# Two heads to a bank for narrow score tiles and narrow maxima, value products and maxima placed by a table

### What does this kernel compute?

```python
scores = jnp.einsum('bhqd,bhkd->bhqk', q, k) / SCALE          # 16 heads of size 8
causal_mask = jnp.arange(seq)[None, :] > jnp.arange(seq)[:, None]
scores = jnp.where(causal_mask, jnp.float32(-1000000000000.0), scores)
probs = jax.nn.softmax(scores, axis=-1)
attn = jnp.einsum('bhqk,bhkd->bhqd', probs, v)
```

### Which lines change?

Units of 256 and 128 queries put two heads into one bank and take one exponential for both. Diagonal turns of 128 and 256 keys put both pairs of heads side by side, with one masking product and one maximum for both. Each pass thus has 40 score tiles and 22 turns, where it had 48 and 26. The turns, which a cost model spread over the slots, now stand in a table (unit, tile) -> turns; the value products, which came one unit late, stand in another, one to two units late. Within the second half the diagonal turns of a row come before the full ones. In the last pass what follows the values comes one unit later. The first feed-forward takes seven early turns in place of nine.

```diff
-HALF0 = [(0, p, i, 0) for i in range(TC) for p in range(PAIRS)]
-HALF1 = [(1, p, i, piece) for i in range(TC) for p in range(PAIRS) for piece in range(2)]
+BOTH = -1
+DIAGONAL = [(i, p) for i in range(TC) for p in ([BOTH] if 2 * (i + 1) * P <= CH else range(PAIRS))]
+HALF0 = [(0, p, i, 0) for i, p in DIAGONAL]
+HALF1 = [t for i in range(TC) for t in [(1, p, i, 1) for i1, p in DIAGONAL if i1 == i] + [(1, p, i, 0) for p in range(PAIRS)]]
 OLD = 2
 TURNS = HALF0[:OLD] + ["max1"] + HALF0[OLD:] + HALF1[:1] + ["max0"] + HALF1[1:]
...
-TURNS_AT = turns_at()
+TURNS_AT = {(0, 0): (0,), (0, 2): (1,), (1, 1): (2,), (1, 2): (3,), (1, 3): (4,), (3, 0): (5,), (3, 1): (6,),
+            (4, 1): (7,), (4, 3): (8, 9), (5, 1): (10,), (5, 3): (11,), (6, 2): (12,), (6, 3): (13,), (7, 1): (14,),
+            (7, 2): (15,), (8, 0): (16,), (8, 1): (17,), (8, 3): (18,), (9, 2): (19,), (9, 3): (20,), (11, 1): (21,)}
+VALUES_AT = {(0, 2): 10, (1, 0): 11, (3, 1): 0, (4, 1): 1, (5, 0): 2, (5, 3): 3, (6, 2): 4, (7, 1): 5, (8, 0): 6,
+             (9, 0): 7, (10, 0): 8, (11, 1): 9}
...
-HEADS = (0, 2, 1, 3)
+def tiles_of(u):
+
+    if 2 * unit_shape(*UNITS[u])[1] <= CH:
+        return [range(PAIRS), range(PAIRS, HQ)]
+    return [(0,), (2,), (1,), (3,)]
...
-                for place, h in enumerate(HEADS):
-                    i = U * HQ + place
+                for place, heads in enumerate(tiles_of(u)):
+                    i, h, n = tile_no(U, place), heads[0], len(heads)
                     act.wait_ge(st_psum, i + 1)
-                    act.activation(pr[:, U % NPB, h, 0:w], ps[:, st_bank(i), 0:w], ACT.Exp).then_inc(exp_done, 1)
-
-                if u == TC:
+                    act.activation(pr[:, U % NPB, h:h + n, 0:w],
+                                   ps[:, st_bank(i), 0:n * w].rearrange("k (h q) -> k h q", h=n), ACT.Exp)\
+                        .then_inc(exp_done, 1)
+
+                if u == TC + 1:
                     evac_o(2 * N)
-                if u == 0 and N:
+                if u == 1 and N:
                     evac_o(2 * N - 1)
...
-                for g in range(2):
-                    r = g * GROUP
-                    ins = pe.matmul(ps[:, banks[g], 0:w], Qs[r:r + ROWS, b, n, half, p, i * P:(i + 1) * P],
-                                    Ks[r:r + ROWS, b, n, piece, p, 0:w], start=True, stop=not diag)
+                heads = range(PAIRS) if pair == BOTH else (pair,)
+                for x, p in enumerate(heads):
+                    for g in range(2):
+                        r = g * GROUP
+                        ins = pe.matmul(ps[:, banks[g], x * w:(x + 1) * w],
+                                        Qs[r:r + ROWS, b, n, half, p, i * P:(i + 1) * P],
+                                        Ks[r:r + ROWS, b, n, piece, p, 0:w], start=x == 0, stop=not diag)
...
-            def scores_t(U, x):
+            def scores_t(U, x, heads):
...
-                ge(pe, exp_done, i + 1 - len(ST_BANKS if i < NLAST else LAST_BANKS))
+                ge(pe, exp_done, i + 1 - st_ring(i))
...
-                for x in range(HQ):
-                    scores_t(U, x)
-                    for k in TURNS_AT[u, x]:
+                for x, heads in enumerate(tiles_of(u)):
+                    scores_t(U, x, heads)
+                    for k in TURNS_AT.get((u, x), ()):
                         if N + 1 < NN or k == OLD:
                             a_turn(N + 1, k)
-                if U:
-                    pv(U - 1)
+                    if (u, x) in VALUES_AT:
+                        v = VALUES_AT[u, x]
+                        if v <= u or N:
+                            pv((N if v <= u else N - 1) * NU + v)
...
+            pv(NN * NU - 2)
             pv(NN * NU - 1)
```

More of the change, by code:

```diff
@@ L85, in turn_no @@
     return N * NTURN + k - (1 if N or k > OLD else 0)
[L88 to L108, removed]
-TURNS_AT = turns_at()
+TURNS_AT = {(0, 0): (0,), (0, 2): (1,), (1, 1): (2,), (1, 2): (3,), (1, 3): (4,), (3, 0): (5,), (3, 1): (6,),
[3 more added lines that the diff above has]
+             (9, 0): 7, (10, 0): 8, (11, 1): 9}
 EARLY = TURNS.index("max0")
 NPB = 3
-NLAST = ((NN - 1) * NU + 1) * HQ
 G_BANK, U_BANKS, C_BANK, EXTRA_BANK, Y_BANK, FRONT_BANK, SIDE_BANK = 0, (1, 2), 3, 4, 6, 5, 7
 O_BANK, A_BANKS, ST_BANKS = 0, ((1, 2), (3, 4)), (5, 6, 7)
-LAST_BANKS = (4, 6, 7, 5)
+LAST_EXTRA_BANK = 4
 PROJ_BANKS = (1, 2, 3)
@@ L124, with tile_no @@
 EARLY_BANKS = (4, 5)
-HEADS = (0, 2, 1, 3)
+def tiles_of(u):
+    if 2 * unit_shape(*UNITS[u])[1] <= CH:
+        return [range(PAIRS), range(PAIRS, HQ)]
+    return [(0,), (2,), (1,), (3,)]
+TILES = [(u, x, heads) for u in range(NU) for x, heads in enumerate(tiles_of(u))]
+NTILE = len(TILES)
+FIRST_TILE = [[v for v, x, heads in TILES].index(u) for u in range(NU)]
+def tile_no(U, x):
+    return U // NU * NTILE + FIRST_TILE[U % NU] + x
+NLAST = tile_no((NN - 1) * NU + 2, 0)
 def early_at():
-    places = [(2, 0), (2, 1), (3, 0), (4, 0), (5, 0), (6, 0), (7, 0), (8, 0), (9, 0)]
+    places = [(2, 0), (3, 0), (4, 0), (5, 0), (6, 0), (7, 0), (8, 0)]
     return dict(zip((((NCH - 1, f), half) for f, half in places), EARLY_KS, strict=True))
@@ L145, in st_bank, with st_ring @@
 def st_bank(i):
-    return ST_BANKS[i % len(ST_BANKS)] if i < NLAST else LAST_BANKS[(i - NLAST) % len(LAST_BANKS)]
+    if i < NLAST:
+        return ST_BANKS[i % len(ST_BANKS)]
+    place = (i - NLAST) % st_ring(i)
+    return st_bank(NLAST - len(ST_BANKS) + place - 1) if place else LAST_EXTRA_BANK
+def st_ring(i):
+    return len(ST_BANKS) + (i >= NLAST)
 def banks_of(a):
@@ L483, in _ @@
                 if unit_shape(cc, j)[2]:
-                    pool.wait_ge(exp_done, (U + 1) * HQ)
+                    pool.wait_ge(exp_done, tile_no(U + 1, 0))
                     v = pr[:, U % NPB, :, 0:P]
@@ L694, in _ @@
                 if N == NN - 1:
-                    if u == 3:
+                    if u == 4:
                         evac_atT(0, PROJ_BANKS[1])
-                    if u == 5:
+                    if u == 6:
                         second.norm(0)
-                    if u == 6:
+                    if u == 7:
                         second.evac_xT(0, FRONT_BANK2)
-                    if u == 7:
+                    if u == 8:
                         evac_atT(1, PROJ_BANKS[1])
-                    if u == 8:
+                    if u == 9:
                         second.evac_lgT(0, FRONT_BANK2)
-                for place, h in enumerate(HEADS):
-                    i = U * HQ + place
+                for place, heads in enumerate(tiles_of(u)):
+                    i, h, n = tile_no(U, place), heads[0], len(heads)
                     act.wait_ge(st_psum, i + 1)
-                    act.activation(pr[:, U % NPB, h, 0:w], ps[:, st_bank(i), 0:w], ACT.Exp).then_inc(exp_done, 1)
-                if u == TC:
+                    act.activation(pr[:, U % NPB, h:h + n, 0:w],
+                                   ps[:, st_bank(i), 0:n * w].rearrange("k (h q) -> k h q", h=n), ACT.Exp)\
+                        .then_inc(exp_done, 1)
+                if u == TC + 1:
                     evac_o(2 * N)
-                if u == 0 and N:
+                if u == 1 and N:
                     evac_o(2 * N - 1)
-                if N == NN - 1 and u == 9:
+                if N == NN - 1 and u == 10:
                     second.tanh(0)
@@ L888, in a_turn @@
                     return
-                half, p, i, piece = turn
+                half, pair, i, piece = turn
                 diag = half == piece
                 w = (i + 1) * P if diag else CH
-                for g in range(2):
-                    r = g * GROUP
-                    ins = pe.matmul(ps[:, banks[g], 0:w], Qs[r:r + ROWS, b, n, half, p, i * P:(i + 1) * P],
-                                    Ks[r:r + ROWS, b, n, piece, p, 0:w], start=True, stop=not diag)
+                heads = range(PAIRS) if pair == BOTH else (pair,)
[5 more added lines that the diff above has]
+                                        Ks[r:r + ROWS, b, n, piece, p, 0:w], start=x == 0, stop=not diag)
                 if diag:
@@ L899, in a_turn @@
                             r = g * GROUP
-                            ins = pe.matmul(ps[:, banks[g], i * P + x * GROUP:w], eye2[r:r + GROUP, x, :],
-                                            mask2[r:r + GROUP, x, x * GROUP:P], start=False, stop=x == 1)
+                            dst = ps[:, banks[g], 0:len(heads) * w].rearrange("q (h k) -> q h k", h=len(heads))
+                            moved = mask2[r:r + GROUP, x, x * GROUP:P].unsqueeze(1)\
+                                .broadcast_to([GROUP, len(heads), P - x * GROUP])
+                            ins = pe.matmul(dst[:, :, i * P + x * GROUP:w], eye2[r:r + GROUP, x, :], moved,
+                                            start=False, stop=x == 1)
                 ins.then_inc(a_psum, 1)
@@ L907, in early @@
                     a_turn(0, EARLY_AT[(c, f), half])
-            def scores_t(U, x):
```

(58 more changed lines are left out.)

### What did one profiled run look like?

The page is one execution under the profiler, slowest core; times in us unless marked ns, Lnnn a source line. Parts: engine busy times, 40 slices in busy tenths (PEclk is TensorE's granted clock), DMA queues, the critical chain, the costliest instruction groups (busy, mean ns, idle before and its releaser), DMA issues.

```text
span 506.0 us, 8865 instructions
## 1 busy us (share of the span) xinstructions
PE 450.6 (89%) x3192; PEld 243.8 (48%) x3192; DVE 375.1 (74%) x799; ACT 323.4 (64%) x689; POOL 185.4 (37%) x195
## 2 busy tenths in 40 slices
PE   1599999999967899898999899999888999999995
PEld 0376666666543333332333333333343777777773
DVE  2959767778777888888878888888735687676853
ACT  4355667564535687877866877778787646554542
POOL 6655545544471303031212212030312345454554
PEclk9889999999997799999979999999999999999999
DMA  8700000312723210202020020000000000000000
GB/s 253 178 1 12 1 2 0 126 42 83 247 91 123 88 41 3 85 2 85 3 84 1 10 77 3 2 2 2 3 1 0 2 0 3 1 22 21 2 21 21
DMA packets 21548, 22.01 MB, mean 43 GB/s; under 512 B 2944, under 2 KB 17152, under 8 KB 21504
## 3 DMA queue, kind: packets, MB, share of 16 engines
q1 hardware_dynamic: 21504, 21.45, 13.9%
HBM read 11.74 MB, written 9.44 MB: 42 GB/s over the span
## 4 chain that ended last, share of the span: by engine, by line
PE 65%; ACT 12%; DVE 12%; issue 5%; POOL 4%; DMA 1%; POOLq 0%; ACTq 0%; DVEq 0%
PE ps L934 14%; PE ps L922 10%; ACT pr L708 8%; PE ps L729 7%; PE ps L731 6%; PE ps L730 6%; DVE m L1208 5%; PE ps L894 4%; PE ps L789 3%; PE ps L773 3%; PE ps L786 3%; PE ps L787 3%; ACT xn L505 2%; POOL rstd L408 2%; POOL hl L447 2%
## 5 line engine op out<-in xcount | busy, mean ns | idle before, releaser
L708 ACT ACTIVATE pr<-ps 128x512 f32<-128x512 f32 (+3 forms) x384 | 159.7, 495 | 50.1 <-PE ps L922 49.9
L1208 DVE TENSOR_REDUCE m<-ps 128x2 f32<-128x1024 f32 (+3 forms) x128 | 125.8, 1021 | 25.2 <-PE ps L894 18.6
L447 POOL TENSOR_TENSOR hl<-pr,hh 128x512 fp32r<-128x512 f32 x80 | 103.4, 1294 | 107.3 <-ACT hh L548 107.2
L922 PE MATMUL ps<-Qs,Ks 50*128 50x512 bf16 (+3 forms) x384 | 98.2, 336 | 10.6 <-ACT pr L708 6.1
L486 POOL TENSOR_SCALAR_AFFINE_SELECT pr<-pr 128x512 f32<-128x512 f32 x64 | 41.9, 655 | 177.4 <-ACT pr L708 177.3
L1125 DVE TENSOR_TENSOR pr<-ps,pr 128x512 f32<-128x512 f32 x80 | 55.1, 689 | 57.1 <-ACT pr L518 46.0
L518 ACT ACTIVATE pr<-ps 128x512 f32<-128x512 f32 x80 | 47.7, 596 | 60.4 <-PE ps L731 59.5
L894 PE MATMUL ps<-Ks,Qs 48*128 48x512 bf16 (+3 forms) x384 | 74.9, 338 | 11.0 <-DVE m L1208 10.0
L934 PE MATMUL ps<-pr,Vs 128*9 128x512 f32 (+3 forms) x768 | 82.1, 500 | 2.7 <-ACT pr L708 1.7
L922 PEld LDWEIGHTS ps<-Qs,Ks 50*128 50x128 bf16 x384 | 28.2, 94 | 93.4 <-ACT pr L708 81.1
L1208 DVE TENSOR_REDUCE mmx<-ps 128x2 f32<-128x256 f32 (+3 forms) x64 | 51.4, 823 | 11.1 <-PE ps L900 10.4
(11 more groups left out here) (127 smaller groups left out, 621.0 us busy)
## 6 DMA issues: line engine op xcount, KB each, us to landing
rows<-oT SPq DMA_DIRECT2D x48, 128.0 KB
Qs<-rows SPq DMA_DIRECT2D x16, 256.0 KB, 3.5
Ks<-rows SPq DMA_DIRECT2D x16, 256.0 KB, 4.2
rows<-pads SPq DMA_DIRECT2D x2, 1024.0 KB, 9.5
out_dram<-x SPq DMA_DIRECT2D x4, 256.0 KB, 2.3
x<-in_x SPq DMA_DIRECT2D x1, 768.0 KB, 10.1
oT<-in_w_gate SPq DMA_DIRECT2D x1, 640.0 KB, 4.6
oT<-in_w_up SPq DMA_DIRECT2D x1, 640.0 KB, 6.1
```

Source lines behind the costliest of these rows:

```text
L447: pool.tensor_tensor(hl[:, g % 2, :], hid_h[:, g % 2, :], hh[:, g % 2, :].bitcast(F32), ALU.subtract)\
L708: act.activation(pr[:, U % NPB, h, 0:w], ps[:, st_bank(i), 0:w], ACT.Exp).then_inc(exp_done, 1)
L922: pe.matmul(ps[:, st_bank(i), 0:w], Ks[r, b, n, j // TC, p, (j % TC) * P:(j % TC + 1) * P], Qs[r, b, n, cc, p, CH - w:CH], start=True, sto ...
L1208: dve.reduce_max(dst, ps[:, banks[0]:banks[1] + 1, 0:w], AX.X).then_inc(a_done, 1)
```

### How fast was the old version?

| | before |
|---|---|
| device time, median of 3 (lowest, highest) | 509.87 us (508.29, 509.98) |
| profiled execution: its time, its span | 507.79 us, 506.0 us |
| granted TensorE clock, mean share | 0.973 |
| TensorE matmul busy | 450.6 us, 89% of the span |
| VectorE busy | 375.1 us, 74% |
| ScalarE busy | 323.4 us, 64% |
| GpSimd busy | 185.4 us, 37% |

### Did it help?

The kernel now needs 3.4% less time.

The changed kernel takes 490.36 us (median of 4, 490.29 to 494.7) beside 509.08 us before (506.97 to 509.98): a ratio of 0.9659, 95% interval 0.9597 to 0.9721, so 17.4 us by the ratio.

What follows compares the result with a forecast made beforehand. With no engine full, it took the attention chain to be bound by TensorE's in-order value products and three buffered score tiles, starving ScalarE. Seven passes at 1.2 us give 8.4 us: 509.9 to 501.5 us, range 492 to 511.

Steps and rivals of the forecast that it cites:

- the term of the maxima: Attention passes: four of 24 maximum turns fewer save VectorE about 0.6 us a pass, and TensorE 16 of 64 mask products.
- the moved value products: Attention passes: moving value products away from the unit's own last exponential takes a little more off the chain; no separate size.
- The term of the score tiles: Narrow attention units: eight of 48 exponentials fewer save 0.7 to 1.4 us a pass, about half reaching the chain.
- The step that put the last pass and the ends at zero: Last attention pass and the ends: no gain counted; only the seven passes with maxima give 8.4 us.
- The rival: Units 3 and 4: ScalarE waits about 1 us twice a pass for value products; about 514 us; slower 0.18.
- No engine is full: Attention passes: TensorE is busy for 91%, VectorE 85%, ScalarE 76%, so none is full.

### Why was the prediction wrong?

The direction was right and the size half of what came. In the traces 17.4 us went: 12.4 are six passes at 2.06 us less, 2.4 a lowered clock that the kernel before met in one pass, 5.25 the last stretch of the attention, less 2.65 that came on at both ends. The main cause of the gain is the packing of the narrow maxima: alone, with turns and value products placed as before and one head to a score tile, it takes the kernel from 507.9 to 497.2 us, and a pass from 27.11 to 25.42 us. It does not act by the work saved: with the 16 masking products a pass given back alone the pass stayed at 25.43 us, with VectorE's reductions given back alone at 25.47 us; and with the new order of turns alone it stayed at 27.05 us. It acts by where the remaining turns (the next pass's scores, which TensorE makes between its score tiles for VectorE's maxima) come to stand in TensorE's order. With 22 in place of 26 the cost model sets none behind the last score tile of units 5 and 6, in front of the value products; a full unit with a turn there takes 2.59 to 3.27 us, one without 2.38 to 2.53 us, and one of only two turns, one of them there, took 2.65 us. (One unit with a turn there took 2.40 us; in it two score tiles lie between that turn and the one before.) Fewer turns are not enough: with both packings and the old value products, the same 22 turns took 25.05 us a pass where the cost model set them and 27.25 us (508.9 us for the kernel) where the table does, behind last tiles.

- The step that failed is the term of the maxima: the forecast counted the four turns by VectorE's busy time, 0.6 us a pass, and 16 small products of TensorE, and put 1.2 us a pass on the chain for everything together. Measured, merging the turns is worth 1.7 us a pass, while each kind of work so counted is worth 0.05 us or less. A turn is a place in TensorE's fixed order and a hand-over of a pair of banks, which TensorE fills and VectorE reads. Behind a unit's last tile it found its pair still being read and held up the value products, in unit 5 of the kernel before for a whole maximum of 1.24 us. The 1.2 us do not follow from the forecast's terms either: half of 1.3 to 2.0 us is 0.65 to 1.0, and the rest was put on the moved value products without a measured row.
- The term of the score tiles was too large: 0.7 to 1.4 us of exponentials a pass, half of it on the chain. The exponentials do get shorter, by 0.33 us in a pair of narrow units, of which a pass has two, but packed alone the score tiles brought 0.36 us a pass and the kernel took 509.6 us beside 507.9. Part of ScalarE's saved time turned into waiting for the next score tile, and TensorE came to wait for GpSimd's mask, 3.9 us in five passes.
- The step that put the last pass and the ends at zero failed as well. With both packings, and turns and value products placed as before, the kernel took 494.95 us and a pass 25.05 us, as long as with the whole change (25.06); what the tables add, 4.6 us, lies in the last stretch (from the copy of the first 512 queries' sums in the seventh pass to the very last copy), which falls to 42.35 us, from 48.86 with the packings alone and 47.60 before. Setting the value products late does it: with them by the table and the turns spread as before the stretch takes 41.57 us. With the packings alone ScalarE stands 5.0 us at a time there for a score tile that comes after value products and transposes, which took up to twice as long at a lowered clock (granted 0.97 over that stretch, 1.00 in the changed kernel); in the changed kernel its longest wait is 2.1 us. Which part of the 5.25 us against the kernel before each wait makes stays open. Part is given back: the time from the last copy to the end grew from 115.44 to 117.13 us. The last pass's side work stands one unit later, and the second feed-forward's routing weights, transposed just before the last copy in the kernel before, now come 1.2 us after it; that this is the reason was not tested by itself.
- The rival was real and did not decide. It said that ScalarE would stand twice a pass, about 1 us each, for the value products of units 0 and 1, with 514 us as the outcome. The change lets the products of units 0 and 1 come more than two units late. ScalarE does stand, as its lines in order of time show in the changed kernel:

```profile
247.69 0.66 ACT L717 ACTIVATE pr<-ps 128x256 f32<-128x256 f32 x2 [1.20 <-PE ps L954]
...
249.62 2.06 ACT L717 ACTIVATE pr<-ps 128x512 f32<-128x512 f32 x4 [1.28 <-PE ps L954]
```

  With the turns spread as before, late value products cost 0.56 us a pass (25.61 us, 25.05 with the packings alone); with the table of turns the loss is won back elsewhere. Against the packings alone units 2 and 3 take 1.3 us longer, units 0 and 1 0.57 us less and units 9 to 11 0.64 us less, so that the pass ends where the packings alone put it. The forecast's sum lacked both this loss and that gain. The tables are not what makes the pass shorter: without any packing they took 512.1 us, slower than before.
- "No engine is full" was right, and the sum should have followed it: with busy time nowhere the limit, the price of an instruction here was where it stood in the order that everything waits for.

The Trainium skill ("Trainium Kernel Development and Optimization", Performance Expectations) calls matmul busy time a bad measure of how close a kernel is to roofline, because matmuls are pipelined. The traces agree: TensorE is busy for 24.2 us of a 25.42 us pass with and without 16 masking products more.

### What carries over to other kernels?

Where one engine runs a fixed order and shares a small ring with another, look at what stands behind each visit to the ring before counting the work in it. Here full units with a visit right in front of the value products took 2.59 to 3.27 us, and those with visits between their score tiles alone 2.38 to 2.53 us; merging visits paid because it left fewer in that place. Shortening an engine that waits moved part of the wait: of the 0.66 us of exponentials that a pass lost by packed score tiles, 0.36 us reached the pass. A new order of one stream can depend on that of another: the table of turns was worth nothing without the late values (508.9 us), and with them 0.55 us a pass, too little to be clear in the kernel's time.

Whether 26 turns, none of them behind a full unit's last tile, would do as well as 22 was not tried, nor the merged turns in the old order.

### What did the runs show of the hardware?

Sixteen masking products of 64 rows a pass, over a hundred in the kernel, cost no measurable time in a TensorE that shows as 95% busy (a pass of 25.43 us with them, 25.42 without; 496.09 and 497.16 us, on two chips). The granted clock differs between runs of one kernel: of four runs of the changed kernel three took 490.3 us with a mean clock of 0.981 of full speed, and one took 494.7 us with 0.972.
